# Two small additions moved from VectorE to GpSimd, and another way out for the last two sequences, in a fused attention and routed-FFN kernel

**Profile.** One profiled execution on the slowest core, in us unless ns is written; L12 is line 12 of the kernel. 1 busy time (PEld: TensorE's weight loads), 2 busy tenths in 40 slices (PEclk: granted clock), 3 DMA queues, 4 the chain that ended last, 5 costly groups with the idle time before them and its releaser, 6 DMA issues.

```text
span 448.4 us, 7857 instructions
## 1 busy us (share of the span) xinstructions
PE 398.0 (89%) x2107; PEld 309.7 (69%) x2107; DVE 381.2 (85%) x1464; ACT 305.8 (68%) x670; POOL 32.8 (7%) x77
## 2 busy tenths in 40 slices
PE   8999999999999998999999999999999978947120
PEld 8786776886787787786877687768777765736110
DVE  4785548789989988999889888898889999998996
ACT  1435767886998599769983798478956885755420
POOL 4000061000000011000101001010101010001110
PEclk9999999999999999999999999999999999966555
DMA  7723503033003243430428004432314144007153
GB/s 226 233 57 92 144 5 118 0 119 111 8 2 118 95 94 59 131 96 24 72 93 190 24 2 90 136 97 32 62 57 99 20 70 72 1 1 118 27 75 109
DMA packets 32907, 35.66 MB, mean 80 GB/s; under 512 B 3370, under 2 KB 28448, under 8 KB 32864
## 3 DMA queue, kind: packets, MB, share of 16 engines
q1 hardware_dynamic: 25024, 27.15, 19.6%
q0 software_dynamic: 7536, 7.48, 12.1%
q10 hardware_dynamic: 304, 0.54, 0.4%
HBM read 19.36 MB, written 15.79 MB: 78 GB/s over the span
## 4 chain that ended last, share of the span: by engine, by line
PE 78%; DVE 9%; ACT 7%; issue 5%; DMA 1%; DVEq 0%; ACTq 0%
PE bank L610 14%; PE bank L627 13%; PE bank L587 12%; PE bank L600 12%; PE bank L649 7%; PE bank L618 4%; PE bank L636 3%; PE bank L575 3%; PE bank L689 3%; PE bank L680 2%; DVE y L2316 1%; DVE res L2330 1%; ACT gath L1365 1%; DVE y L2293 1%; ACT xhat L1256 1%
## 5 line engine op out<-in xcount | busy, mean ns | idle before, releaser
L627 PE MATMUL bank<-v,probsT 128*128 128x257 f32 x320 | 79.3, 382 | 2.0 <-ACT probsT L1293 0.9
L610 PE MATMUL bank<-h,g 128*128 128x128 f32 (+3 forms) x256 | 78.6, 434 | 0.0
L627 PEld LDWEIGHTS bank<-v,probsT 128*128 128x128 f32 x320 | 58.1, 190 | 14.7 <-issue 3.7
L600 PE MATMUL bank<-m_ga,h 128*128 128x258 f32 x256 | 65.4, 382 | 2.1 <-ACT onehotT L1359 1.6
L587 PE MATMUL bank<-h,a_sb 128*128 128x512 f32 x128 | 60.0, 594 | 0.0
L600 PEld LDWEIGHTS bank<-m_ga,h 128*128 128x128 f32 x256 | 46.2, 190 | 13.5 <-issue 5.1
L610 PEld LDWEIGHTS bank<-h,g 128*128 128x128 f32 x256 | 42.7, 190 | 16.4 <-issue 9.3
L2032 POOL DMA_DIRECT2D out<-res x14 | 17.9, 1280 | 346.8 <-DVE res L2330 255.1
L1282 ACT ACTIVATE bank<-bank,v 128x128 f32<-128x128 f32 (+1 forms) x64 | 31.8, 498 | 15.7 <-PE bank L610 15.5
L1287 ACT ACTIVATE probs<-probs,negmax 128x128 f32<-128x128 f32 (+1 forms) x64 | 35.8, 562 | 6.3 <-DVE negmax L2145 6.0
L1306 ACT ACTIVATE wide<-x,nmr,rstd 128x256 f32<-128x256 f32 x64 | 35.2, 594 | 4.1 <-DVE nmr L2090 4.1
(11 more groups left out here) (183 smaller groups left out, 792.4 us busy)
## 6 DMA issues: line engine op xcount, KB each, us to landing
x<-in_L_attn_x SPq DMA_DIRECT2D x16, 512.0 KB, 3.9
out<-x SPq DMA_DIRECT2D x14, 512.0 KB, 5.0
out<-res POOLq DMA_DIRECT2D x14, 512.0 KB, 6.3
gb_row<-gate_rows SPq DMA_DIRECT2D x16, 256.0 KB, 3.4
a_row<-gate_rows SPq DMA_DIRECT2D x14, 256.0 KB, 3.6
out<-res SPq DMA_DIRECT2D x2, 512.0 KB, 3.5
wide<-in_L_wmod SPq DMA_DIRECT2D x1, 768.0 KB, 8.2
wide<-in_L_wmod ACTq DMA_DIRECT2D x1, 512.0 KB, 5.8
```

The costliest lines, as they stand in the source:

```text
L600: last = mm(ps[:, 0:VW], h[s][:, c, t * P:(t + 1) * P], m_ga[p % 2][s][:, c, :], start=(c == 0), stop=(c == KC - 1))
L610: last = mm(ps[:, 0:w], g[s][:, c, t * P:(t + 1) * P], h[s][:, c, 0:w], start=(c == 0), stop=(c == KC - 1))
L627: last = mm(ps[:, 0:D + 1], probsT[s][t][:, j * P:(j + 1) * P], v_sb[s][:, j, 0:D + 1], start=(j == 0), stop=(j == t))
```

**Starting point.**

- time, median of 3 runs: 448.58 us (447.64 to 449.85)
- profiled execution, its own time: 450.27 us
- its span: 448.4 us
- TensorE busy: 398.0 us (89%)
- VectorE busy: 381.2 us (85%)
- ScalarE busy: 305.8 us (68%)
- GpSimd busy: 32.8 us (7%)
- granted TensorE clock, mean: 0.946

**Task.**

```python
mod = (silu(c) @ wmod).reshape(16, 6, 1, 256)
sa, ca, ga, sb, cb, gb = (mod[:, j] for j in range(6))
ga, gb = sign(ga) * max(|ga|, .25), sign(gb) * max(|gb|, .25)

h = layernorm(x) * (1 + ca) + sa
x = x + ga * attention(h)          # causal, scores |q.k|/16, softmax, one head of 256
h = layernorm(x) * (1 + cb) + sb
x = x + gb * ffn(h)

def ffn(x):                        # routed: the best cluster, then the best of its 8 tiles
    cluster = argmax(calibrate(x @ cluster_signatures.T))   # 8 clusters
    tile = argmax(calibrate(x @ signatures.T)[cluster])     # 8 tiles in it
    comp = tanh(gelu(x @ w1 + b1) @ w2 + b2)                # 2 numbers
    hh = relu(comp @ spline_w1[tile] + spline_b1[tile])     # 16 numbers
    y = x + (hh @ spline_w2[tile] + spline_b2[tile]) * directions[tile] * scale
    return layernorm(y) * gamma + beta
```

**Change tried.**

- `ms` (16 operations) and `base` move from VectorE to GpSimd. From pair 3 on, `ms` waits there for the first `y_` of an FFN group, an operation in which VectorE reads PSUM; `base` waits for the first `y_` of its own group.
- `BY_SUM` goes from 8 to 9: group 8 now leaves as `xo` and an accumulating `ay` as well, so only group 9 has a `base`. `ob(9)` and `base(9)` use the second half of `res`.
- `send` for group 9 is cut in two transfers of two tiles each.
- PSUM banks are assigned anew, and the lists of all engines are put in another order (about 3,900 lines of the diff; the ends are shown).

```diff
-        BY_SUM = len(GROUPS) - 2
+        BY_SUM = len(GROUPS) - 1
...
-            def send(g, i):
-                spq.wait_ge(alone_rdy, NT * (before(g) + i + 1))
-                spq.dma_start(out_v[GROUPS[g][i]], res[:, NT * i:NT * (i + 1), :]).then_inc(sent, 16)
+            def send(g, u):
+                spq.wait_ge(alone_rdy, NT * before(g) + 2 * u + 2)
+                spq.dma_start(out_v[GROUPS[g][0]][:, 2 * u:2 * u + 2, :], res[:, NT + 2 * u:NT + 2 * u + 2, :]).then_inc(sent, 16)
...
+            xo(8, 0)
...
-            send(8, 0)
-            send(9, 0)
+            for i in range(0, 2):
+                send(9, i)
...
         @block.gpsimd
+            def ms(p, s):
+                if seq(p, s) == 0:
+                    pool.wait_ge(m_rdy, 1)
+                if p == 0:
+                    pool.wait_ge(ga_own[s], 1)
+                else:
+                    pool.wait_ge(ga_ld[p % 2][s], 16 * ((p + 1) // 2))
+                need(pool, v_done, NT * seq(p - 2, s) + NT)
+                if p > 2:
+                    pool.wait_ge(y_rdy, NT * seq(p - 3, 0) + 1)
+                tt(m_ga[p % 2][s][:, :, 0:D], m_sb[:, :, :],
+                   a_row[p % 2][s][:, 0:D].unsqueeze(1).broadcast_to([P, KC, D]), ALU.mult).then_inc(ms_rdy, 1)
+
+            def base(g, u):
+                (p, s), t = of_group(g, u // 2), slice(2 * (u % 2), 2 * (u % 2) + 2)
+                pool.wait_ge(gb_ld[g % 2][u // 2], 16 * gb_uses(g, u // 2))
+                pool.wait_ge(x2_rdy, NT * seq(p, s) + 2 * (u % 2) + 2)
+                pool.wait_ge(summed[1], 16 * len(with_slot(range(BY_SUM), 1)))
+                pool.wait_ge(y_rdy, NT * before(g) + 1)
+                tt(res[:, NT + 2 * u:NT + 2 * u + 2, :], x2[p % 2][s][:, t, :],
+                   gb_row[g % 2][u // 2][:, 1:2, :].broadcast_to([P, 2, D]), ALU.add).then_inc(base_rdy, 1)
...
+            for i in range(0, 2):
+                ms(0, i)
+            for i in range(0, 2):
+                ms(1, i)
+            ms(2, 0)
             sp_sig()
+            ms(2, 1)
             sp_rest()
+            for i in range(0, 2):
+                ms(3, i)
             ay(0, 0)
+            ms(4, 0)
             ay(1, 0)
...
+            ay(2, 0)
+            for i in range(0, 2):
+                ms(5, i)
+            ay(2, 1)
+            for i in range(0, 2):
+                ms(6, i)
             for i in range(0, 2):
                 ay(3, i)
-            for i in range(0, 2):
-                ay(4, i)
+            ay(4, 0)
+            for i in range(0, 2):
+                ms(7, i)
+            ay(4, 1)
...
             for i in range(0, 2):
                 ay(7, i)
+            ay(8, 0)
+            for i in range(0, 2):
+                base(9, i)

         @block.vector
-            def ms(p, s):
...
-            def base(g, u):
...
-                    rest = res[:, t, :]
-                stt(out=res[:, t, :], in0=y[:, t, :], scalar=ln3["rstd"][:, t:t + 1], in1=rest,
+                    rest = res[:, NT + t, :]
+                stt(out=res[:, t, :] if g < BY_SUM else rest, in0=y[:, t, :], scalar=ln3["rstd"][:, t:t + 1], in1=rest,
...
             for i in range(0, 4):
                 y_var(9, i)
+            for i in range(0, 4):
+                oa(9, i)
             for i in range(0, 3):
-                oa(9, i)
-            y_nw(9, 0)
-            base(9, 0)
-            y_nw(9, 1)
-            base(9, 1)
-            y_nw(9, 2)
-            oa(9, 3)
+                y_nw(9, i)
             for i in range(0, 4):
                 ob(9, i)
```

More of the change, by code:

```diff
@@ L849, in _ @@
[L849 to L860, removed]
+            HT(2, 3)
+            for i in range(0, 3):
+                FS(2, i)
+            S_(2, 1, 0)
+            PT_(2, 0, 2)
+            AT(2, 0, 1)
+            for i in range(1, 3):
+                S_(2, 1, i)
@@ L885, in _ @@
+            for i in range(1, 3):
                 FS(3, i)
-            PT_(3, 0, 1)
+            OHT(2, 0)
+            G_(3, 1, 1)
             GA(2, 0)
@@ L902, in _ @@
[L902 to L908, removed]
+            for i in range(6, 8):
+                GA(2, i)
+            HD(3)
+            PT_(3, 0, 3)
+            V_(3, 1, 3)
+            S_(3, 1, 2)
+            AT(3, 0, 3)
+            PT_(3, 1, 0)
+            S_(3, 1, 3)
+            XT(4, 0, 0)
+            PT_(3, 1, 1)
+            BT(2, 0)
             AT(3, 1, 0)
-            BT(2, 0)
@@ L963, in _ @@
[L963 to L969, removed]
+            S_(4, 1, 1)
+            V_(4, 1, 3)
+            S_(4, 1, 2)
+            PT_(4, 0, 3)
+            PT_(4, 1, 0)
+            HD(4)
+            for i in range(2, 4):
+                AT(4, 0, i)
+            BT(3, 0)
             for i in range(0, 2):
                 XT(5, 0, i)
+            PT_(4, 1, 1)
+            AT(4, 1, 0)
@@ L1097, in _ @@
+            AT(6, 0, 1)
+            GA(5, 5)
+            PT_(6, 0, 2)
+            V_(6, 1, 3)
+            for i in range(6, 8):
+                GA(5, i)
+            AT(6, 0, 2)
+            HD(6)
+            BT(5, 0)
+            PT_(6, 0, 3)
+            PT_(6, 1, 0)
+            S_(6, 1, 2)
             AT(6, 0, 3)
+            XT(7, 0, 0)
             AT(6, 1, 0)
+            XT(7, 0, 1)
             PT_(6, 1, 1)
             S_(6, 1, 3)
+            BT(5, 1)
             G_(7, 0, 0)
+            PT_(6, 1, 2)
@@ new lines, in _ @@
+            for i in range(3, 5):
+                GA(6, i)
+            AT(7, 0, 1)
+            for i in range(5, 7):
+                GA(6, i)
+            G_(7, 1, 1)
+            AT(7, 0, 2)
+            GA(6, 7)
+            PT_(7, 0, 3)
+            S_(7, 1, 0)
+            V_(7, 1, 2)
+            AT(7, 0, 3)
+            BT(6, 0)
+            for i in range(1, 3):
+                S_(7, 1, i)
+            HD(7)
+            for i in range(1, 3):
+                BT(6, i)
+            V_(7, 1, 3)
@@ L1164, in _ @@
+            S_(7, 1, 3)
+            for i in range(0, 2):
+                PT_(7, 1, i)
+            BT(6, 3)
+            AT(7, 1, 0)
             for i in range(0, 2):
                 HT(8, i)
-            PT_(7, 1, 1)
             AT(7, 1, 1)
@@ new lines, in _ @@
+            b_exp(2, 0, 1)
+            b_abs(2, 0, 3)
+            for i in range(3, 5):
+                c_xh(2, i)
+            b_g(2, 1, 0)
+            for i in range(5, 7):
+                c_xh(2, i)
+            a_gs(3)
+            c_xh(2, 7)
+            c_h2(2, 0)
+            b_pt(2, 0, 1)
+            c_h2(2, 1)
+            for i in range(2, 4):
+                c_ga(0, i)
+            a_xh(3, 0, 0)
+            c_h2(2, 2)
+            a_xh(3, 0, 1)
+            c_h2(2, 3)
+            b_exp(2, 0, 2)
@@ new lines, in _ @@
+            c_oht(3, 0)
+            c_fs(4, 2)
+            ecl(4)
+            c_ga(3, 0)
+            b_pt(4, 0, 1)
+            c_ga(3, 1)
+            c_oht(3, 1)
+            c_ga(3, 2)
+            a_xh(5, 0, 0)
+            b_abs(4, 1, 0)
+            c_ga(3, 3)
+            b_exp(4, 0, 3)
+            c_ga(3, 4)
+            b_pt(4, 0, 2)
+            for i in range(5, 7):
+                c_ga(3, i)
+            b_exp(4, 1, 0)
+            gelu_table()
+            c_ga(3, 7)
+            a_xh(5, 0, 1)
@@ new lines, in _ @@
+            b_abs(4, 1, 1)
+            tanh(3)
+            b_abs(4, 1, 2)
+            b_pt(4, 0, 3)
+            a_xh(5, 0, 2)
+            gelu(4)
+            exp_table()
+            b_pt(4, 1, 0)
+            a_xh(5, 0, 3)
+            b_exp(4, 1, 1)
+            a_xh(5, 1, 0)
+            elo(4)
+            b_pt(4, 1, 1)
+            a_xh(5, 1, 1)
+            for i in range(0, 2):
+                a_h(5, 0, i)
+            b_abs(4, 1, 3)
+            b_exp(4, 1, 2)
+            b_g(5, 0, 0)
@@ new lines, in _ @@
+            for i in range(1, 3):
+                c_fs(5, i)
+            ecl(5)
+            b_pt(5, 0, 1)
+            b_abs(5, 1, 0)
+            c_ga(4, 0)
+            c_oht(4, 1)
+            b_abs(5, 1, 1)
+            for i in range(1, 3):
+                c_ga(4, i)
+            for i in range(0, 2):
+                b_exp(5, 1, i)
+            gelu_table()
+            c_ga(4, 3)
+            b_pt(5, 0, 2)
+            for i in range(4, 7):
+                c_ga(4, i)
+            a_xh(6, 0, 0)
@@ L1805, in _ @@
+            c_xh(6, 7)
+            b_exp(6, 0, 1)
+            c_h2(6, 0)
+            b_pt(6, 0, 0)
+            for i in range(1, 3):
+                c_h2(6, i)
+            b_exp(6, 0, 2)
+            c_h2(6, 3)
+            c_fs(6, 0)
+            for i in range(0, 2):
+                b_g(6, 1, i)
+            a_gs(7)
+            c_fs(6, 1)
             y_gs(4)
-            b_pt(6, 0, 0)
-            c_oht(5, 0)
-            for i in range(1, 3):
-                c_fs(6, i)
+            c_fs(6, 2)
@@ new lines, in _ @@
+            for i in range(4, 7):
+                c_xh(7, i)
+            y_gs(5)
+            c_h2(7, 0)
```

(309 more changed lines are left out.)

2839 lines of the change are left out of this document (1215 added, 1624 removed), and 16 rows, old and new, of the table BANK.

**Estimate beforehand.** TensorE was taken to bound the steady part and VectorE the last 49 us. Terms of 0.5 + 2.2 + 0.5, about 3.2 us, were kept as 2.8, giving 445.8 us, range 441.8 to 450.0.

**Outcome.** Run time stayed within half a per cent, down by 0.34%.

| | before | changed |
|---|---|---|
| median, 20 runs each on the same chips | 449.19 us | 447.81 us |
| lowest to highest | 447.64 to 453.62 | 446.33 to 448.67 |
| ratio, 95% interval | | 0.9966 (0.9951 to 0.9980) |
| span of the profiled execution | 448.4 us | 446.0 us |
| VectorE busy | 381.2 us | 378.3 us |

The change makes the kernel 1.4 us faster, 0.34%. The profiled execution of before took 450.27 us, about 1.1 us over its median, and that of the changed kernel 447.84 us, at its median; so the spans differ by more (2.4 us) than the medians do. Executions of one kernel also differ with the TensorE clock that they were granted: the kernel before took 447.8 to 448.0 us where its mean was 0.956 of full speed, and 448.9 to 449.9 us where it was 0.945 to 0.949.

The account below looks back on a forecast made before the run.

Parts of the forecast that it names:

- The bounds of the stretches: Whole kernel: TensorE bounds the steady part (busy 39.9 of 40 us), VectorE the last 49 us (43 us busy).
- Half a microsecond for the gate multiplications: Steady part: nothing directly; perhaps 0.5 us gained as VectorE reaches its own stretch with a little less behind it.
- 2.2 us for the four base additions: VectorE's last stretch: additions costing 2.7 us leave VectorE, two vanishing and two going to GpSimd; 2.2 us off the path.
- 0.5 us for the store in halves: End of kernel: 3.4 us remain for the last transfer; sending half of it earlier takes off 0.5 us.
- Lists and banks as a reason to keep 0.4 us in hand: Whole kernel: all lists and banks change as well, so of about 3.2 us gain only 2.8 is kept.
- The rivals: Late base on GpSimd eating most of the gain, or value matmuls waiting; slower by over 0.5% given 0.18.
- 451 us: Value matmuls find gated matrices late, TensorE stops some 0.5 us for each of ten sequences; slower by over 0.5%: 0.18.
- The base was not late for the closing operations: Last group: GpSimd's base, waiting for a landing near 440 us, ends near 443, which could eat most of the gain.

**Why the forecast had the direction right and half the size.**

The forecast was 2.8 us of gain, 445.8 us; measured were 447.81 us, 1.4 us of gain. It priced work moved from VectorE to GpSimd as work removed, and two additions that filled a wait as time on the path.

**The main cause.** The gain comes from the new lists, banks and way out, and the work on GpSimd gives part of it back. With both moved pieces put back on VectorE and all else left as changed, the kernel took 446.49 us, ratio 0.9954 to the kernel before, against 0.9966 for the change as it stands. With the gate multiplications alone put back it took 446.81 us (0.9940), 1.0 us less than the changed kernel; with the two base additions alone put back, 447.35 us (0.9958), 0.46 us less. The intervals, about 0.2% either way, overlap, so the medians show that the gain does not need GpSimd, and it is the traces that show what GpSimd costs: with both put back the last attention product ends 0.9 us sooner, and the way from the last group's statistics to its closing operations is 0.5 us shorter.

**The bounds of the stretches: right.** TensorE sets the pace until about 390 us, VectorE from there. In the steady part the first and the last product of probabilities and values lie 348.1 to 348.3 us apart, whether all gate multiplications run on VectorE or ten of them on GpSimd.

**Half a microsecond for the gate multiplications: wrong in sign.** It was to come from a VectorE that arrives with less behind it. Measured: a cost of 1.0 us, and it arises in the opening. With only the six multiplications of the opening put back on VectorE the median span was 445.1 us, as with all sixteen (445.0), against 446.0 for the changed kernel. While two GpSimd multiplications ran there, VectorE's addition of 256 columns took 1.50 us instead of 0.41 and its subtraction of eight columns 1.24 us instead of 0.17. The value addition behind them was late, and TensorE waited 0.90 us:

```profile
34.62 1.99 PE L612 MATMUL bank<-h,g 128*128 128x512 f32 x4 [0.90 <-DVE v L2167]
```

The forecast looked at the steady part, where ten of the multiplications could stand on either engine without effect, and not at the opening, where the order of a few operations sets the start of everything behind. The later holds are in the trace as well (1.62 and 1.92 us instead of 0.6 at 190 and 193 us) and cost nothing, as TensorE had work.

**2.2 us for the four base additions: wrong, and the largest miss.** They brought nothing: the two that moved cost 0.46 us more than they freed, and the two that vanished saved nothing. The two that moved to GpSimd freed about 1.0 us between the last Newton steps and cost 1.4 us just ahead of them: the first variance operation, a subtraction of four columns, took 1.59 us under GpSimd's additions and 0.17 us when they were left out, and then all behind it came 1.35 us sooner. The two that vanished gave nothing on the lists of before: with only the way out changed, VectorE stood idle for 1.25 us in their place, as the spline of the last group waits for its gathered row. They had been filling a wait: from the copy of the last one-hot to the closing operations it is 13.41 us with them and 13.41 us without. In the changed kernel's order other work stands there, and the wait is 0.3 us.

**0.5 us for the store in halves: right, somewhat small.** From the end of the last closing operation to the end of the span it is 2.6 us instead of 3.4.

**Lists and banks as a reason to keep 0.4 us in hand: wrong in sign.** By the medians they carry the larger part. The way out alone, on the lists of before, gave 0.83 us (ratio 0.9979, 0.9961 to 0.9998), and the whole without GpSimd's additions 2.1 us; about 1.3 us are left for lists and banks, a rough figure, as the two intervals overlap. In the traces the one-hot of the last sequence is ready 4.0 us earlier (426.1 against 430.1 us) and the closing operations of the group ahead of it go into the wait behind it. Which of the moves in the lists does it, and what the new banks add, was not tried.

**The rivals.** TensorE did not stop for gated matrices: the value matmuls have 0.0 us of idle time before them, so 451 us did not come. The base was not late for the closing operations either: GpSimd finished it at 438.95 us, 2.7 us ahead of their start at 441.70. The forecast had the additions wait until about 440 us for the landing of the last accumulating transfer; they began at 435.94 us, 0.8 us after that transfer's issue at 435.16. The landing they need is that of the last transfer out of the same half of `res`, issued at 429.60. What hurt was the effect on VectorE.

**How a GpSimd operation holds VectorE.** Ones with two inputs in SBUF are held while a GpSimd addition or multiplication runs (1.59 us instead of 0.17; 1.50 instead of 0.41). So was one with a single SBUF input, a scaling of 64 columns in SBUF at 234.6 us, 0.92 us instead of 0.19. The one of 1.59 us began under the first of two GpSimd additions and ended with the second (437.39 to 438.98; the second ended at 438.95). Those of which one input lies in PSUM, and the norm statistics, are not in these traces. VectorE and GpSimd in the changed kernel around the first wait for y:

```profile
125.56 2.53 POOL L2043 TENSOR_TENSOR m_ga<-m_sb,a_row 128x512 f32<-128x512 f32 x2 [68.45 <-DVE y L2321]
125.69 0.74 DVE L2327 BATCH_NORM_STATS2 st<-y 128x6 f32<-128x256 f32 x2
126.36 0.85 DVE L2321 SCALAR_TENSOR_TENSOR y<-gath,mag,bank 128x256 f32<-128x256 f32 x2
127.13 0.74 DVE L2327 BATCH_NORM_STATS2 st<-y 128x6 f32<-128x256 f32 x2
```

Here the hold-back works: VectorE reads PSUM or takes statistics for all of the 2.5 us and loses nothing. It fails where the y operations stand apart, as at 190 us:

```profile
190.28 1.26 POOL L2043 TENSOR_TENSOR m_ga<-m_sb,a_row 128x512 f32<-128x512 f32 x1 [42.75 <-DVE y L2321]
190.41 1.62 DVE L2230 TENSOR_TENSOR lin<-cal,knot_lin 128x448 f32<-128x448 f32 x1
```

The wait releases GpSimd at one y, and the next operation of VectorE has two SBUF inputs. The Trainium skill, in "SBUF — State Buffer", section "Who interferes with whom", says that VectorE and GpSimd share a pair of SBUF ports, that a VectorE instruction with two SBUF inputs contends with a GpSimd instruction that reads SBUF, that one in a 2-port mode contends with GpSimd as well, and that whoever comes first has the pair for the whole instruction. The traces agree in the cases shown: 1.59 us instead of 0.17 with two SBUF inputs, and 0.85 us for a pair with an input in PSUM, which takes 0.87 elsewhere. The scaling with one SBUF input (0.92 us instead of 0.19) fits if it ran in such a mode, which the traces do not name.

**What to carry to other kernels.**

Price work moved from VectorE to GpSimd as what it takes from VectorE's neighbours: up to the whole length of the GpSimd operation (here 0.5 to 1.4 us for each held operation, beside additions that take GpSimd 1.3 us and VectorE 0.68), unless VectorE's next operations for all that time read PSUM or are norm statistics; one semaphore at the start of such a stretch does not hold it there. Here that price was paid where VectorE sets the pace and in the opening, and was nothing in the steady part, where TensorE does. And before an operation is counted as saved, see whether it stands ahead of a wait: if it fills one, its removal leaves the wait. When terms of 0.1% are compared between traces, compare their granted clocks first.

**What the runs showed of the hardware that was not expected.**

- A VectorE operation of four columns took 1.59 us beside a GpSimd addition, so the cost of the neighbourhood does not go by the size of the VectorE operation. 13.7 us of work left VectorE, and its busy sum fell by 2.9 us; the eight operations held by half a microsecond or more make 7.8 us of the difference (summed over their usual lengths); the rest was not traced.
- A GpSimd record can be long because it stands in line: right behind the issue of an accumulating transfer its multiplication is recorded with 1.77 us instead of 1.26, but it starts 0.5 us before the issue ends (192.33 against 191.50 + 1.30 = 192.80) and ends 1.30 us behind it.
- The granted TensorE clock fell from 2.4 to 1.2 GHz at about 394 to 398 us in most of the traced executions, after TensorE had run short of work, but at 370.5 us for 3.4 us in one whose lists ahead of that point were those of before. That one ended its attention part 1.0 us later after a start 0.6 us earlier. In five of the eight traces the clock came back for 2 to 7 us between 404 and 413 us; in the changed kernel's it did not, and half a microsecond of its distance to the kernel with all moved work back on VectorE may hang on that.
